# Layer-1 attention: the turned queries made 512 tokens at a time, two entries of the batch ahead, through DRAM

### Which function is being tuned?

```python
q = _rmsnorm(x @ wq_a.T, q_a_ln_w) @ wq_b.T          # 128 latents -> 32 heads x (64 + 64)
q_nope, q_pe = q[..., :NOPE], q[..., NOPE:]
kv = _rmsnorm(ckv, kv_a_ln_w) @ wkv_b.T
q_pe = _apply_rope(_deinterleave(q_pe), cos, sin)    # x * cos + rotate_half(x) * sin
k_pe = _apply_rope(_deinterleave(k_pe), cos, sin)
scores = jnp.einsum('bqhd,bkhd->bhqk', q_full, k_full) * softmax_scale   # causal
attn = jax.nn.softmax(scores, axis=-1)
out = jnp.einsum('bhqk,bkhd->bqhd', attn, v).reshape(B, S, H * VD)
return out @ wo.T                                    # then x = x + s * silu(gate)
```

### What was edited?

The queries come from 32 units instead of 128 chunks. A unit is four heads for the 512 tokens of two entries, in three pieces (two of rotated rows, one of latent rows); each is three matmuls with the query weights held and the tokens' turned latents moving, so a piece comes out with heads on partitions and needs no transposes. VectorE rotates a piece across partitions in three multiplies of 512 columns, GpSimd adds, ScalarE copies the latent piece, and the sync queue stores all to DRAM in twelve transfers. Each step's four heads come back by a transfer issued three steps ahead into a ring of four. Seven of the first pair's eight units are made among the gates of the first stage and one at the start of the attention; the others in the attention, one in four steps, a pair ahead, and none in the last 32 steps. The latents' low parts are made once in the first stage. The two fills of zeros for the second layer are issued from ScalarE's queue instead of the sync queue's. The weights' columns and the heads' order are laid out to match.

```diff
--- before.py
+++ after.py
...
+        s.queries = nc.dram_tensor("turned_queries", [NB // 2, 4, 8, KC, 4, P], F32, kind="Internal").ap()
...
+            sp.dma_start(s.tables_t, a["consts"][:, P:LAYER1_AT].rearrange("p (k n) -> p k n", k=2)).then_inc(
+                tables_in, 16)
             for i in range(NB):
                 if i + 1 < NB:
 
                     sp.wait_ge(foldo, i + 1)
                     bring_wo(2 * i + 2)
                     bring_wo(2 * i + 3)
-                keep_gate(2 * i)
-                keep_gate(2 * i + 1)
+                for t in (2 * i, 2 * i + 1):
+                    keep_gate(t)
+                    if t > UNITS_FROM:
+                        u = t - UNITS_FROM - 1
+                        for par in range(2):
+                            sp.wait_ge(s.q_added, 2 * u + par + 1)
+                            keep_rope_piece(sp, s, 0, u, par)
+                        sp.wait_ge(s.l_out, u + 1)
+                        keep_latent_piece(sp, s, 0, u)
 
         @block.gpsimd
...
+            for u in range(7):
+                for par in range(2):
+                    add_turned(pool, s, u, par)
...
                 sc.activation(G[:, t % GATE_BUFS], G[:, t % GATE_BUFS], ACT.Silu).then_inc(silu_done, 1)
                 if t == 4:
                     for g in range(4):
                         act.wait_ge(lat_turned, g + 1)
-                        sc.activation(s.QAT[:, 4 * g:4 * g + 4], psum(g).rearrange("p (t n) -> p t n", t=4),
-                                      ACT.Copy).then_inc(qat_out, 1)
+                        sc.activation(s.QAH[:, 4 * P * g:4 * P * g + 4 * P], psum(g), ACT.Copy).then_inc(qat_out, 1)
+                if UNITS_FROM <= t < NT - 1:
+                    latent_piece_leaves(act, s, t - UNITS_FROM, psum(2))
 
...
+                if UNITS_FROM <= t < NT - 1:
+                    for par in range(2):
+                        take_rope(dve, s, t - UNITS_FROM, par, psum(par))
...
+                if UNITS_FROM <= t < NT - 1:
+                    u = t - UNITS_FROM
+                    pe.wait_ge(kt_out, 4)
+                    for part in range(3):
+                        if u:
+                            pe.wait_ge(s.l_out if part == 2 else s.roped, u if part == 2 else 2 * u + part - 1)
+                        make_piece(pe, s, 0, u, part, psum(part))
+
+
+def query_slots(s):
+    s.u, s.w, s.lat = s.carve(2, 4 * P), s.carve(2, 4 * P), s.carve(4 * P)
+
+
+def make_piece(pe, s, pair, u, part, bank):
+
+    at = P * (2 * u + part) if part < 2 else H * ROPE + P * u
+    tokens = ds(pair * 4 * P, 4 * P)
+    for i, (of_w, of_q) in enumerate(PASSES):
+        last = s.nc.tensor.matmul(bank, s.Wq[:, of_w, at:at + P], (s.QAL if of_q else s.QAH)[:, tokens],
+                                  start=(i == 0), stop=(i == 2))
+    last.then_inc(s.made, 1)
+
+
+def take_rope(dve, s, unit, par, bank):
+    v = s.nc.vector
+    dve.wait_ge(s.made, unit * 3 + par + 1)
+    if not (isinstance(unit, int) and unit == 0):
+        dve.wait_ge(s.u_kept[par], unit * 64)
+
+    def over_e(table, rows):
+        return table[rows].unsqueeze(1).broadcast_to([table[rows].shape[0], 2, SEQ])
+
+    q, u, w = (t.rearrange("p (e n) -> p e n", e=2) for t in (bank, s.u[:, par], s.w[:, par]))
+    low, high, whole = slice(0, P // 2), slice(P // 2, P), slice(0, P)
+    cos, sin = s.tables_t[:, 0], s.tables_t[:, 1]
+    v.tensor_tensor(u, q, over_e(cos, whole), ALU.mult)
+    v.tensor_tensor(w[low], q[high], over_e(sin, high), ALU.mult)
+    v.tensor_tensor(w[high], q[low], over_e(sin, low), ALU.mult).then_inc(s.roped, 1)
+
+
+def add_turned(pool, s, unit, par):
+    pool.wait_ge(s.roped, unit * 2 + par + 1)
+    s.nc.gpsimd.tensor_tensor(s.u[:, par], s.u[:, par], s.w[:, par], ALU.add).then_inc(s.q_added, 1)
+
+
+def latent_piece_leaves(act, s, unit, bank):
+    act.wait_ge(s.made, unit * 3 + 3)
+    if not (isinstance(unit, int) and unit == 0):
+        act.wait_ge(s.l_kept, unit * 64)
+    s.nc.scalar.activation(s.lat, bank, ACT.Copy).then_inc(s.l_out, 1)
+
+
+def to_queries(s, pair, u, row, head):
+    return s.queries[ds(pair, 1), :, u, row:row + 32, head].rearrange("o t r n -> (o r) t n")
+
+
+def keep_rope_piece(sp, s, pair, u, par):
+    for half in range(2):
+        for hd in range(2):
+            at = 64 * half + 32 * hd
+            sp.dma_start(to_queries(s, pair, u, 32 * half, 2 * par + hd),
+                         s.u[at:at + 32, par].rearrange("p (t n) -> p t n", t=4)).then_inc(s.u_kept[par], 16)
+
+
+def keep_latent_piece(sp, s, pair, u):
+    for head in range(4):
+        sp.dma_start(to_queries(s, pair, u, ROPE, head),
+                     s.lat[32 * head:32 * head + 32].rearrange("p (t n) -> p t n", t=4)).then_inc(s.l_kept, 16)
...
-        def chunk(self, b, m, n):
+        def piece(self, b, m, pair, e, first):
             pe = self.pe
-            qt = (m // 8 + 1) % 2
-            pe.wait_ge(chunk_free := roped, n + PRO) if not (isinstance(n, int) and n + PRO <= 0) else None
-            if m % 8 == 0:
-
-                pe.wait_ge(q_low, 1 if m < 0 else b * 2 + (2 if m == 0 else 3))
-            u = m % 8
-            for i, (of_q, of_w) in enumerate(PASSES):
-                last = nc.tensor.matmul(psum(6)[:, 0:4 * KC], qs[:, of_q, qt], Wq[:, of_w, 4 * KC * u:4 * KC * (u + 1)],
-                                        start=(i == 0), stop=(i == 2))
-            last.then_inc(chunk_done, 1)
-
-        def turn_q(self, b, m, n):
-
-            pe = self.pe
-            pe.wait_ge(q_added, n + PRO)
-            if not (isinstance(n, int) and n + PRO <= 1):
-                pe.wait_ge(q_out, n + PRO - 1)
-            if m >= 0 and not (isinstance(b, int) and b == 0 and k1_before(m) <= 0):
-                pe.wait_ge(k1_out, b * 8 + k1_before(m))
-            for hh in range(4):
-                last = nc.tensor.transpose(psum(4)[0:KC, P * hh:P * hh + P], qtok[:, (m - 1) % 2, hh], ident)
-            last.then_inc(q_turned, 1)
+            unit, part = unit_of(b, m), (0, None, 1, 2)[m % 4]
+            if part == 0:
+                pe.wait_ge(s.l_out, unit)
+            elif part == 2:
+                pe.wait_ge(s.roped, unit * 2 + 2)
+            elif m in (6, 14) and not (first and m == 6):
+                pe.wait_ge(proj_used, b * 2 + (0 if m == 6 else 1))
+            else:
+                pe.wait_ge(s.roped, unit * 2 + 1)
+            make_piece(pe, s, pair + 1, 4 * e + m // 4, part, psum(6))
...
-            pe.wait_ge(q_out, b * 16 + 8 * qt + 4 * (u // 4 + 1))
-            for hh, h in enumerate(heads(m)):
-                last = nc.tensor.matmul(ps[:, w * hh:w * hh + w], QT[0:KC, qt, h], s.KT[0:KC, ds(b * SEQ, w)],
+            pe.wait_ge(q_in[m % QT_RING], b * 64 + 16 * (m // QT_RING + 1))
+            for hh in range(4):
+                last = nc.tensor.matmul(ps[:, w * hh:w * hh + w], QT[0:KC, m % QT_RING, hh], s.KT[0:KC, ds(b * SEQ, w)],
                                         start=False, stop=True, skip_group_check=True)
             last.then_inc(scored, 1)
...
-            pe.wait_ge(roped, chunks_before(b, m, n, live))
+            if making(b):
+                pe.wait_ge(s.roped, unit_of(b, m) * 2 + 1)
+            elif b == NB - 2 and m == 5:
+                pe.wait_ge(s.l_out, 4 * NB)
+            else:
+                pe.wait_ge(proj_used, bb * 2 + qt)
             w.project(bb, qt)
...
-            if chunk_here(b, m, live):
-                if m in (5, 13) and not (first and m == 5):
-                    pe.wait_ge(proj_used, b * 2 if m == 5 else b * 2 + 1)
-                w.chunk(b, m, n)
+            if making(b) and m % 4 != 1:
+                w.piece(b, m, pair, e, first)
         if not live:
             values_here()
             turn_second_keys()
         if two:
             w.turn_p(two[1], n - 2, 0)
-        if chunk_turned(b, m, live):
-            w.turn_q(b, m, n)
...
-            if chunk_here(b, m, live):
-                rope(dve, b, m, n)
-            if m in (1, 9) and not last_entry(b):
-
-                tile = b * 2 + (2 if m == 1 else 3)
-                dve.wait_ge(q_staged, tile + 1)
-                v.tensor_tensor(qs[:, LOW, m // 9], s.QAT[:, ds(tile, 1)].rearrange("p t n -> p (t n)"),
-                                qs[:, HIGH, m // 9], ALU.subtract).then_inc(q_low, 1)
-                tile = None
+            if making(b) and m % 2 == 0:
+                take_rope(dve, s, unit_of(b, m), m // 2 % 2, psum(6))
...
-    def rope(dve, b, m, n):
-        v = nc.vector
-        par, k = m % 2, (m // 8 + 1) % 2
-        q = psum(6)[:, 0:4 * KC].rearrange("p (h c) -> p h c", h=4)
-        dve.wait_ge(chunk_done, n + PRO + 1)
-        if not (isinstance(n, int) and n + PRO < 2):
-
-            dve.wait_ge(q_turned, n + PRO - 1)
-
-        def over_h(table):
-            return table.unsqueeze(1).broadcast_to([P, 4, table.shape[-1]])
-
-        v.tensor_tensor(qtok[:, par], q, over_h(cos[:, k]), ALU.mult)
```

(158 more changed lines are left out.)

127 lines of the change are left out of this document (50 added, 77 removed).

### Where does the old version spend its time?

One profiled execution on the slowest core, in us unless ns is written; L12 is line 12 of the kernel. 1 busy time (PEld: TensorE's weight loads), 2 busy tenths in 40 slices (PEclk: granted clock), 3 DMA queues, 4 the chain that ended last, 5 costly groups with the idle time before them and its releaser, 6 DMA issues. The chain is left out here.

```text
span 1439.9 us, 25117 instructions
## 1 busy us (share of the span) xinstructions
PE 1354.4 (94%) x7894; PEld 1147.0 (80%) x7895; DVE 692.6 (48%) x1634; ACT 557.5 (39%) x1766; POOL 615.4 (43%) x527
## 2 busy tenths in 40 slices
PE   6999899999999999999976879999999999999996
PEld 6934477878787878788755869999999999999992
DVE  6362376666676767676745822222323232222227
ACT  3431266565656565656535421121212111121214
POOL 0020155454545444444526447070735353472443
PEclk9899999999999999999998989999999999999999
DMA  9025791000000000000006678182855455582548
GB/s 301 1 88 137 261 385 50 16 15 15 15 15 15 15 15 15 15 15 15 16 8 209 219 253 263 32 299 59 294 181 195 167 186 174 180 281 78 150 157 314
DMA packets 73663, 184.20 MB, mean 128 GB/s; under 512 B 6640, under 2 KB 15232, under 8 KB 73296
## 3 DMA queue, kind: packets, MB, share of 16 engines
q0 software_dynamic: 25056, 96.99, 20.1%
q1 hardware_dynamic: 42944, 76.38, 16.1%
q10 hardware_dynamic: 5616, 10.23, 2.0%
HBM read 127.74 MB, written 55.84 MB: 127 GB/s over the span
## 5 line engine op out<-in xcount | busy, mean ns | idle before, releaser
L1922 PE MATMUL bank<-expert_weights,rows_t 128*128 x1872 | 360.2, 348 | 4.2 <-DVE rows_t L1832 4.2
L1922 PEld LDWEIGHTS bank<-expert_weights,rows_t 128*128 128x128 f32 x1872 | 341.9, 190 | 8.1 <-issue 4.9
L1005 ACT ACTIVATE room<-bank,room 128x256 f32<-128x256 f32 (+1 forms) x512 | 209.3, 416 | 115.4 <-DVE room L918 115.4
L1033 POOL TENSOR_TENSOR room<-room 128x1024 f32<-128x1024 f32 (+1 forms) x128 | 187.9, 1468 | 119.6 <-DVE room L895 119.6
L1844 DVE TENSOR_TENSOR x_keep<-x_keep,bank 128x400 f32<-128x400 f32 x78 | 44.5, 571 | 304.1 <-ACT x_keep L1764 302.7
L769 PE MATMUL bank<-room 96*128 (+2 forms) x1024 | 188.9, 327 | 0.0
L1149 POOL TENSOR_TENSOR expert_weights<-x_keep,expert_weights 128x1600 fp32r<-128x1600 f32 (+2 forms) x49 | 159.9, 3265 | 52.2 <-DMA expert_weights<-w 51.6
L769 PEld LDWEIGHTS bank<-room 96*128 96x128 f32 x1024 | 159.1, 191 | 13.6
L1945 PE MATMUL bank<-expert_weights,act_t 128*128 x702 | 167.3, 392 | 1.9 <-ACT act_t L1769 1.0
L1044 POOL TENSOR_TENSOR room<-room 128x256 f32<-128x256 f32 x128 | 93.1, 727 | 171.1 <-DVE room L979 169.8
L1945 PEld LDWEIGHTS bank<-expert_weights,act_t 128*128 128x128 f32 x702 | 132.7, 189 | 27.2 <-issue 2.4
(11 more groups left out here) (260 smaller groups left out, 1814.9 us busy)
## 6 DMA issues: line engine op xcount, KB each, us to landing
expert_weights<-w POOLq DMA_DIRECT2D x31, 800.0 KB, 6.9
x_keep<-w POOLq DMA_DIRECT2D x28, 800.0 KB, 5.2
x_keep<-w POOLq DMA_DIRECT2D x14, 768.0 KB, 5.3
expert_weights<-w POOLq DMA_DIRECT2D x14, 768.0 KB, 7.0
rows_by_expert<-room SPq DMA_DIRECT2D x1, 9984.0 KB, 29.8
results_by_row<-room SPq DMA_DIRECT2D x1, 9984.0 KB, 55.4
x_keep<-rows_by_expert SPq DMA_DIRECT2D x39, 256.0 KB, 4.0
results_by_row<-x_keep ACTq DMA_DIRECT2D x39, 256.0 KB, 3.7
```

The lines of the kernel that those rows point to most:

```text
L1005: last = sc.activation(Pr[:, m % 4, hh, 0:w], scores_bank(m)[:, w * hh:w * hh + w], ACT.Exp, bias=nb[:, par, hh:hh + 1], accum_out=sm[:, p ...
L1033: g.tensor_tensor(pr, pr, rs[:, one[1] % 2].unsqueeze(2).broadcast_to([P, 4, w]), ALU.mult).then_inc(normed, 1)
L1922: last = mm(psum(2 * hf + w)[:, 0:HF], xgT[:, par, of_x, P * k:P * k + P], W[:, ds(off + (of_w * SLOT + (k * 2 + w) * FF + hf * HF), HF)], ...
```

### How fast was the old version?

| | |
|---|---|
| time, median of 3 runs | 1442.58 us (1441.43 to 1445.02) |
| profiled execution, its own time | 1441.77 us |
| span of its profile | 1439.9 us |
| PE busy over the span | 1354.4 us, 94% |
| DVE, ACT, POOL busy | 692.6 us (48%), 557.5 us (39%), 615.4 us (43%) |
| DRAM traffic | 127.74 MB read, 55.84 MB written |

### What did the forecast say?

The prediction took TensorE to bound the attention loop, busy 193.72 of 200 us. Its terms, -81 + 9 + 8 + 10 = -54 us, gave 1388 us, range 1360 to 1425 us, with faster at 0.83.

### Faster or slower?

Change in run time: +6.9%.

The changed kernel takes 1541.41 us (median of 4 runs, 1540.07 to 1542.94) where the kernel before takes 1442.01 us: ratio 1.0686, interval 1.0666 to 1.0706. The profiled execution spans 1538.7 us, 98.8 more than the 1439.9 of before. TensorE, weight loads aside, is busy for 1334.4 us (1354.4 before), so part of the work that was to go did go, and idle time took more than its place (85.5 us before, 204.3 after).

A forecast was written before the change was run, and what follows sets the result against it.

The forecast's parts named there:

- 134 us of TensorE's sequence: Attention loop: 120 chunks with their transposes go, at 1.12 us each, freeing 134 us of TensorE.
- the 24 units made in the attention add 53: Attention loop: 24 units of nine 512-column matmuls, 0.244 us each, cost TensorE 53 us.
- the forecast's 1.12 us a chunk: Attention step before the change: three query matmuls, 0.69 us, plus four transposes, 0.43 us, of TensorE's time.
- the +9 us for the eight units made outside the loop: Outside the loop: eight units cost 18 us against 9 us for the eight chunks ahead of it, +9.
- the +8 us, net, for the fill that moves to ScalarE's queue: Attention start: fill issued ahead of first exponentials, fighting first query loads, +8 us net of the prologue that goes.
- the +10 us for VectorE's longer rotations: Attention loop: each rotation holds VectorE 2.1 us ahead of the copy of turned probabilities; 10 us allowed.
- the 81 us that the forecast saw saved: Attention loop: 134 us of chunks and transposes replaced by 53 us of units, 81 us less on TensorE.
- The rival in the forecast: Shared-bank waits, 1.2 us over 72 pieces, and the fill's full 21 us cancel the saving: about 1453 us; slower 0.12.

### Why was the prediction wrong?

**The main cause.** The forecast was 1388 us and the kernel took 1541.41, 99.4 us more than before. By the traces 53.3 us were lost ahead of the attention's first row maximum, 42.8 in its first entry of the batch and 25.9 in the next five; the last two entries gave 22.8 back. The first and largest part comes from the seven units (each makes the queries of four heads for two entries) that were put into the first stage and there closed into a ring of waits with the sync queue: that stage ended at 228.1 us instead of 163.0. A unit's stores stood on the in-order queue behind the next tile's weights and gate, the next unit's rotation waited for these stores to free the one set of buffers (VectorE 50.2 us in all), and TensorE waited for the rotation. Moving only the stores ahead of the next tile's gate ended the stage 21.9 us earlier; only giving every second unit its own buffers, 24.2 us. Five edits together (these two, half as many stores of the same bytes, the second fill of zeros issued 14 steps later, and the latent pieces of two steps in another bank) ended it 42.6 us earlier, at 185.5, with TensorE busy all the time from 160 to 182 us, and the kernel then took 1460.67 us.

**The saving of matmul time was mostly there.** The forecast was that the 120 chunks of the old way, with their transposes, would give up 134 us of TensorE's sequence, and the 24 units made in the attention add 53. In the loop a piece of three matmuls takes 0.80 us from its start to the next instruction's, so a unit takes 2.4 where 2.2 was reckoned. The attention's last 32 steps, which make no queries after the change, took 110.4 us in place of 133.2; by the forecast's 1.12 us a chunk their 24 chunks were worth 27. Where pieces are made the saving did not show, as told below.

**The step that failed first: the +9 us for the eight units made outside the loop.** It priced TensorE's work and nothing else. That work was nearly right: with the five edits, and no long waits of VectorE for stores left, the first row maximum came 11.8 us later than before the change, against the 9 forecast. But the queue that the stores were put on, what it stands waiting for there, and the single set of buffers were not looked at; with them it came 53.3 us later.

**The second: the +8 us, net, for the fill that moves to ScalarE's queue.** The two fills of zeros for the second layer are issued there just ahead of the first exponentials. The attention's first entry became 42.8 us longer. ScalarE stood 26.6 us behind the second fill's issue. With only the second fill issued 14 steps later its issue took 0.39 us and that entry was 19.1 us shorter, but about 10 us came back in the next entry beside the moved traffic. With only half as many stores (same bytes) the first entry was 13.8 us shorter; with all five edits it took 74.9 us, still 11.1 more than before the change. So the blocked issue and the number of transfers each had a large part; that the rest is traffic was not shown by a run of its own. The forecast had nothing for the stores.

**The third: the +10 us for VectorE's longer rotations.** The five entries behind the first, which make queries before and after the change, did not win their share of the 81 us that the forecast saw saved; they lost 25.9 us. Over four of them TensorE's busy time fell by only 10.3 us, as the projections took 10.8 longer, and its idle time rose by 33.2 to 41.6 (the entries took 22.9 us more). Of this idle time 28.7 us are waits for the one bank that pieces and projection share, and 6.4 for the copy of the probabilities behind the rotation. With the latent pieces of two steps in another bank the pieces' own waits fell from 13.3 to 2.3 us and an entry by only 1.6 us, because the wait for VectorE's copy rose by 7.5 and that of the projection by 2.4: in sum the idle time fell by 0.8 us. VectorE holds TensorE either way, as the forecast feared, at a higher price than it allowed.

**What the wait before the projection does to its speed.** The projection of 24 matmuls took 5.86 us in the kernel before, at a granted clock of 1.00. After the change one of them took 8.44 us: TensorE was busy 3.04 of the 5 us from 502 us and 2.91 of those from 507, and the granted clock was 0.50 from 511 to 516, the lower of its two levels (1.2 of 2.4 GHz), and 1.00 from 517 on. The Trainium skill, "TensorE: Matmul & The Clock Gate", section "HAM oscillation — how this bites in real kernels", tells of bursts of matmuls that start cold after a wait, there for a DMA; the trace agrees, here with a wait for VectorE and 2.6 us for this projection. Over the eight projections of the four entries it is 57.6 us in place of 46.8.

**The rival in the forecast.** Its strongest way to a slower kernel was waits on the shared bank, 1.2 us at each of 72 pieces, and the fill's full 21 us, for a time of about 1453 us. The sum does not come out: with the 81 us saved and the 9 for the units outside the loop, these terms give 1478 from 1442.6. Both of its parts were there, but at other sizes: the pieces' waits were 13.3 us at 48 pieces, 0.3 each, with 15.4 more at the eight projections, and the fill's issue took 26.6. It too had no term for the stores in the first stage.

**What stays open.** With all five edits the kernel is still 1.0111 to 1.0148 times the kernel before. By its trace that is 11.8 us up to the first row maximum, 11.1 in the first entry and 20.1 in the next five, less 22.7 in the last two and 2 behind them. What another order of VectorE's work in a step would give (the copy ahead of the rotation), or a bank for the projection alone, was not tried.

### What carries over to other kernels?

When work is moved into an earlier stage "because there is room", price the queue it will stand in as well as the engine: write down what that in-order queue waits for just ahead of the new transfers, and which buffer cannot be reused before they land. A transfer that frees a buffer belongs directly behind what fills it, or the buffer needs a second copy. When matmul time is taken out of a loop that TensorE bounds, look for the waits that had just not shown (a shared bank, an order on VectorE): here they took back more than the gain, and the clock fell with them.

### What did the runs show of the hardware that was not expected?

- The same fill of 9984 KB took 26.61 us to issue directly behind another of its size, and 0.39 us when that one had landed; the first of the pair took 0.44 us to issue. The engine that issued the pair was lost to its other work for most of the 36.5 us that the first took to land; on the sync queue of the kernel before the second issue took 21.25 us, the first's landing 29.8.
- Half as many stores with the same bytes left the first stage almost as it was (4.4 us), and shortened by 13.8 us an entry in which loads, stores and fills were in flight together.
